# Attention scores of one bank as one product of 512 columns per row group, in an eight-core four-layer transformer kernel

## The chip, the cores and the metric

The kernel runs on the 8 cores of one Trainium2 chip. Each core takes one sequence of the batch, and the cores exchange nothing during the run. The time of a run is the time on the device of the slowest core, so a core that is not the slowest costs nothing. Before the change the median of three runs is 139.31 us (138.54 to 139.46). Lower is better.

The engines are named as in the profile: PE (the matrix engine; PEld is its loading of the stationary operand), DVE (vector), ACT (scalar), POOL (gpsimd), SP (the queue that issues most DMAs). The four score banks are four of the eight banks of PSUM, each 128 partitions by 512 f32.

## The reference, cut to what matters

x and ctx have shape (8, 128, 128). Four layers follow each other, each of cross-attention and a mixture of experts:

```python
x = x + _L0_xattn_ref(_layernorm(x, axis=-1), ctx_1024, ctx_1024, ...)
x = x + _L0_ffn_ref(_layernorm(x, axis=-1), ...)
...   # layers 1, 2, 3 in the same way; layer 3's attention has a self-attention and a dense block around it
```

In layers 0 to 2 attention has 16 heads of 8 features, in layer 3 it has 8 heads of 16. The scores of a head are the products of 128 query rows and 128 key rows over 8 (16) features, a mask is added, and a softmax over the keys follows. All data are f32.

## The kernel before, in words

**Heads in row groups.** The 128 rows of the transposed query qT fall into four groups of 32 rows, `group(j)` for j = 0 to 3. A group holds the features of four heads of 8 (layers 0 to 2) or of two heads of 16 (layer 3). DVE writes key_rows (spread_key, L484 to L495): slots(l) copies of the transposed keys side by side, 128 columns each, copy i with the rows of all heads but the i-th of each group set to zero. slots(l) is 4 in layers 0 to 2 and 2 in layer 3. A product of the 32 rows of group j of qT with the 32 rows and 128 columns of copy i of key_rows is then the score block of head i of group j, and it goes to columns 128i to 128i+127 of bank j (`score_bank[j]`).

**The order of PE's work around the scores.** PE's instructions stand in the order of the program. In attention(l) (L776) they are: the query, the masks (mask_scores and mask_turned, identity times a bf16 mask of 512 columns, L722 to L730), `scores(l)` (L732), one more mask, `turned_scores(l)` (L741: the same products with the operands exchanged, four or two per bank), `shift_scores` (L748: adds the negated maximum of each row, one bank after the other), then sums and mixes of the probabilities (L759, L763), the output projection and the feed-forward part. `scores` waits for key_rows and qT and raises the semaphore "scores" once, with its last product. DVE waits for it and takes the maximum of each of the four banks in turn (L523 to L525). ACT takes the exponentials of the turned banks (L363) as they become ready.

**What the program makes of a product.** Every f32 product of the program stands in the trace as two loads of the stationary operand (LDWEIGHTS) and two MATMUL passes, so scores(l) of 16 products has 32 MATMUL rows. All products of the program are recorded at line L695, inside the helper mm; they are told apart by their tiles (scores<-key_rows,qT).

**Transfers.** The experts' weights (20 MB with the rest) come through SP's queue and are on their way through most of the first 78 us. PE's program is one straight run of some 2750 instructions without a loop, and the instruction code itself is brought by DMA too (queue q8 of the profile).

Of the kernel before, what the change touches and what calls it, by code (L numbers as in the profile page):

```python
# [62 lines left out]
def build(nc, dram):  # L63
    with ExitStack() as stack:
        def sb(name, cols, dtype=F32):
            return stack.enter_context(nc.sbuf_tensor(name, [128, cols], dtype))[:, :]
# [3 lines left out]
        def sem(name):  # L70
            if name not in sems:
                sems[name] = stack.enter_context(nc.semaphore(name))
            return sems[name]
# [47 lines left out]
        qT = sb("qT", S)  # L121

        key_rows = sb("key_rows", 4 * S)
# [33 lines left out]
        score_bank = [stack.enter_context(nc.psum_tensor(f"scores{i}", [128, 512], F32))[:, :] for i in range(4)]  # L157
# [11 lines left out]
        def slots(l):  # L169
            return 4 if l < 3 else 2  # L170
# [4 lines left out]
        def group(j):  # L175
            return slice(32 * j, 32 * j + 32)
# [7 lines left out]
        def used(l, bank):  # L184
            return bank[:, 0:128 * slots(l)]
# [507 lines left out]
        def _(pe):  # L693
            def mm(out, left, right, start=False, stop=False):
                return pe.matmul(out, left, right, start=start, stop=stop, skip_group_check=True)  # L695
# [20 lines left out]
            def project(bank, weights, pair, moving):  # L716

                for j in range(4):
                    last = mm(bank[group(j), 0:128], weights[:, 32 * pair:32 * pair + 32],
                              moving[:, 128 * (4 * pair + j):128 * (4 * pair + j) + 128], start=(pair == 0), stop=(pair == 1))  # L720
                return last
# [10 lines left out]
            def scores(l):  # L732
                pe.wait_ge(sem("key_rows"), l + 1)
                pe.wait_ge(sem("qT"), l + 1)
                for i in range(slots(l)):
                    for j in range(4):
                        last = mm(score_bank[j][:, 128 * i:128 * i + 128], qT[group(j)],
                                  key_rows[group(j), 128 * i:128 * i + 128], start=(l == 3 and i == 0), stop=True)
                last.then_inc(sem("scores"), 1)

            def turned_scores(l):  # L741
# [40 lines left out]
            def attention(l):  # L782
# [22 lines left out]
                else:  # L805
# [6 lines left out]
                    pe.wait_ge(sem("q_raw"), 1)  # L812
                    mask_turned(0, 1)
                scores(l)
                if l == 0:
                    mask_turned(0, 2)
# [175 lines left out]
            for half, bank in enumerate((k_bank, q_bank)):  # L992
                pe.wait_ge(sem(f"load_x{half}"), 16)
                for b in range(4):
                    last = pe.transpose(bank[:, 128 * b:128 * b + 128], x_all[:, 4 * half + b], ident)
# [6 lines left out]
            for pair in range(2):  # L1002
                pe.wait_ge(sem("load_ctx_first" if pair == 0 else "load_ctx_second"), 16 + 16 * pair)
                last = project(k_bank, in0[:, K0:K0 + 64], pair, ctx_all)
                if pair == 1:
                    last.then_inc(sem("key"), 1)
                last = project(t_bank, in0[:, V0:V0 + 64], pair, ctx_all)
# [3 lines left out]
            for pair in range(2):  # L1011
                last = project(q_bank, q_weights, pair, xT_all)
# [16 lines left out]
            for c in range(DENSE_CHUNKS):  # L1029
                last = mm(score_bank[3][:, c:c + 1], dense[:, 128 * c:128 * c + 128], columns[:, N2:N2 + 1], start=True,  # L1030
                          stop=True)
# [24 lines left out]
            for c in range(DENSE_CHUNKS):  # L1056
                pe.wait_ge(sem("dense_odd") if c % 2 else sem("dense_even"), c // 2 + 1)
                at = 128 * (DENSE_CHUNKS + c)
                last = mm(q_bank[:, 0:128], hidden[0][:, 128 * c:128 * c + 128], dense[:, at:at + 128],
                          stop=(c == DENSE_CHUNKS - 1))  # L1060
# [145 lines left out]
```

## Time and profile before

| | |
|---|---|
| median of 3 runs | 139.31 us (138.54 to 139.46) |
| the profiled execution | 138.68 us |
| its span on the slowest core (core 1) | 136.5 us |
| spans of the 8 cores | 134.0 to 136.5 us |
| granted clock of PE, all cores | 1.0 |
| PE busy | 127.4 us (93%), 1346 passes |
| PE loads | 105.1 us (77%), 1346 |
| DVE, ACT, POOL busy | 46%, 35%, 15% |
| DMA busy | 9 tenths until about 78 us, then nearly none |

The time of an execution is its span plus what lies around it, here 138.68 - 136.5 = 2.18 us. "Busy" of PE includes overlapping passes, so 93% says that there is nearly always something on PE, not that it runs at its peak. "issue" in a row stands for time in which an engine waited for nothing that the profile shows.

### The profile page before, as it was taken

What the parts mean: (1) busy time and instruction counts of PE and PEld (TensorE: products, weight loads), DVE (VectorE), ACT (ScalarE), POOL (GpSimd) and SP (SyncE); (2) the same over time, 40 slices, a digit from 0 to 9 for tenths busy, and PEclk for the clock granted to TensorE, in tenths of its full rate; (3) what the DMA queues carried; (4) which work ended last, traced back from release to release, by engine and by line L of the source; (5) the groups of instructions that cost most, each with busy time, mean ns of one, the idle gap of its engine ahead of it and who ended that gap; (6) DMA issues with size and microseconds to landing.
All of it is one profiled execution on the core that took longest, in us unless ns stands there. A gap on an engine that the chain in (4) does not pass through costs nothing.

```text
span 136.5 us, 3325 instructions; the slowest of 8 cores (134.0 to 136.5 us)
## 1 busy us (share of the span) xinstructions
PE 127.4 (93%) x1346; PEld 105.1 (77%) x1346; DVE 63.4 (46%) x216; ACT 48.4 (35%) x119; POOL 20.5 (15%) x49
## 2 busy tenths in 40 slices
PE   6999999999999959999999999989999969999992
PEld 2466877899966846999999578879999627573992
DVE  1265355754554433664335453433123764545652
ACT  0350723322160632321134209165667315320440
POOL 7363002100001001220000100131000414123200
PEclk9999999999999999999999999999999999999999
DMA  2993198999999999999888700000000000000000
GB/s 72 264 258 121 23 234 267 275 308 331 327 344 351 317 330 335 309 338 339 316 260 262 268 5 0 5 2 0 0 5 0 0 0 0 5 0 0 0 0 19
DMA packets 7237, 21.46 MB, mean 157 GB/s; under 512 B 940, under 2 KB 2100, under 8 KB 7224
## 3 DMA queue, kind: packets, MB, share of 16 engines
q1 hardware_dynamic: 6784, 20.75, 48.0%
q10 hardware_dynamic: 440, 0.52, 1.3%
q8 instruction: 10, 0.16, 0.5%
q14 instruction: 3, 0.02, 0.1%
HBM read 21.20 MB, written 0.07 MB: 156 GB/s over the span
## 4 chain that ended last, share of the span: by engine, by line
PE 80%; DVE 9%; DMA 4%; issue 3%; POOL 1%; ACT 1%; DVEq 0%
PE scores L695 38%; PE key_bank L695 12%; PE query_bank L695 10%; PE max_bank L695 9%; DMA gates<-x_all_in 4%; PE turn_bank L695 3%; DVE stats L462 2%; PE key_bank L751 2%; PE max_bank L751 1%; PE turn_bank L751 1%; PE query_bank L751 1%; DVE x L619 1%; DVE hiddens L586 1%; POOL rstd_all L274 1%; DVE moments L472 1%
## 5 line engine op out<-in xcount | busy, mean ns | idle before, releaser
L695 PE MATMUL scores<-fT,experts 128*128 128x128 f32 x320 | 41.2, 277 | 0.3 <-DVE hiddens L586 0.3
L695 PEld LDWEIGHTS scores<-fT,experts 128*128 128x128 f32 x320 | 38.2, 192 | 0.6 <-DVE hiddens L586 0.5
L274 POOL TENSOR_TENSOR rstd<-moments,minus_half 128x1 f32<-128x1 f32 x10 | 5.5, 552 | 85.9 <-DVE moments L472 85.9
L391 ACT ACTIVATE gates<-scores 128x384 f32<-128x384 f32 (+1 forms) x16 | 8.7, 544 | 27.0 <-PE scores L695 27.0
L586 DVE TENSOR_TENSOR hiddens<-gates,scores 128x256 f32<-128x256 f32 (+1 forms) x32 | 11.0, 384 | 13.9 <-ACT gates L391 13.0
L695 PE MATMUL query_bank<-experts,hiddens 128*128 128x128 f32 x86 | 11.7, 275 | 0.0
L524 DVE TENSOR_REDUCE neg_max<-scores 128x4 f32<-128x512 f32 (+1 forms) x16 | 8.9, 616 | 4.8 <-PE scores L695 4.8
L399 ACT ACTIVATE hiddens<-scores,columns 128x128 f32<-128x128 f32 x32 | 9.0, 373 | 5.7 <-PE scores L695 5.7
L695 PE MATMUL max_bank<-experts,hiddens 128*128 128x128 f32 x78 | 10.8, 277 | 0.0
L695 PEld LDWEIGHTS query_bank<-experts,hiddens 128*128 128x128 f32 x86 | 10.6, 192 | 0.0
L695 PEld LDWEIGHTS max_bank<-experts,hiddens 128*128 128x128 f32 x78 | 9.7, 192 | 0.0
L363 ACT ACTIVATE probs<-key_bank 128x512 f32<-128x512 f32 (+1 forms) x4 | 2.2, 544 | 15.9 <-PE key_bank L751 15.9
L527 DVE RECIPROCAL sum_recip<-scores 128x128 f32<-128x128 f32 x4 | 3.8, 958 | 8.0 <-PE scores L695 8.0
L695 PE MATMUL key_bank<-experts,hiddens 128*128 128x128 f32 x52 | 7.1, 275 | 0.0
L619 DVE SCALAR_TENSOR_TENSOR x<-max_bank,share,x 128x128 f32<-128x128 f32 x12 | 4.2, 351 | 5.6 <-PE max_bank L695 5.4
L619 DVE SCALAR_TENSOR_TENSOR x<-query_bank,share,x 128x128 f32<-128x128 f32 x12 | 4.2, 350 | 4.9 <-PE query_bank L695 4.3
L695 PEld LDWEIGHTS key_bank<-experts,hiddens 128*128 128x128 f32 x52 | 6.5, 192 | 0.0
L695 PE MATMUL scores<-probs,value_blocks 128*32 128x128 f32 x112 | 5.0, 273 | 1.4 <-issue 1.4
L695 PE MATMUL query_bank<-idle 128*128 128x512 bf16 x20 | 6.3, 379 | 0.0
L695 PE MATMUL turn_bank<-idle 128*128 128x512 bf16 x13 | 5.0, 534 | 1.0 <-POOL idle L284 1.0
L695 PEld LDWEIGHTS scores<-key_rows,qT 32*128 32x128 f32 x112 | 3.6, 186 | 2.3 <-issue 2.3
L619 DVE SCALAR_TENSOR_TENSOR x<-key_bank,share,x 128x128 f32<-128x128 f32 x8 | 2.8, 351 | 5.1 <-PE key_bank L695 4.8
(260 smaller groups left out, 212.9 us busy)
## 6 DMA issues: line engine op xcount, KB each, us to landing
experts<-exp_in SPq DMA_DIRECT2D x8, 768.0 KB, 19.4
experts<-exp_in SPq DMA_DIRECT2D x8, 576.0 KB, 11.3
experts<-exp_in SPq DMA_DIRECT2D x8, 512.0 KB, 18.9
experts<-exp_in SPq DMA_DIRECT2D x8, 256.0 KB, 6.6
rows<-rows_in SPq DMA_DIRECT2D x1, 640.0 KB, 22.1
att<-att_in SPq DMA_DIRECT2D x2, 260.0 KB, 11.1
att<-att_in SPq DMA_DIRECT2D x1, 516.0 KB, 21.8
experts<-dense_in SPq DMA_DIRECT2D x1, 512.0 KB, 4.3
```

What stands on the lines that cost most here:

```text
L274: pool.tensor_tensor(rstd[n].unsqueeze(2), split3(moments[n], TILES[n])[:, :, 1:2], minus_half[:, 0:TILES[n]].unsqueeze(2), ALU.pow).then_ ...
L363: act.activation(prob_unit(l, j), used(l, turned_bank[j]), ACT.Exp).then_inc(sem("exp"), 1)
L391: act.activation(gate[e % 2][:, 0:n], score_bank[e % 2][:, 0:n], FUNCTION[l]).then_inc(sem("activated"), 1)
L399: act.activation(hidden[e % 2][:, part], plain_bank(l, e, c), FUNCTION[l], bias=columns[:, b1:b1 + 1] if l == 2 else 0.0).then_inc(sem(f"h ...
L462: last = dve.bn_stats(stats[n][:, TUPLES * b:TUPLES * b + 6], tile)
L472: last = dve.bn_aggr(moments[n][:, 2 * b:2 * b + 2], stats[n][:, TUPLES * b:TUPLES * b + TUPLES])
L524: dve.tensor_reduce(neg_max[:, 4 * j:4 * j + n], split3(used(l, score_bank[j]), n), AX.X, ALU.max, negate=True).then_inc(sem("max"), 1)
L527: chain(dve.reciprocal(sum_recip, sum_bank[:, 0:128]))
L586: dve.tensor_tensor(hidden[e % 2][:, part], gate[e % 2][:, part], score_bank[2 + i][:, 0:128 * chunks], ALU.mult).then_inc(sem(f"hidden{l} ...
L619: dve.scalar_tensor_tensor(x, down_bank[e % 3][:, 0:128], share[l][:, e:e + 1], x, ALU.mult, ALU.add).then_inc(sem("expert_added"), 1)
L695: return pe.matmul(out, left, right, start=start, stop=stop, skip_group_check=True)
L751: last = pe.matmul(turned_bank[j][:, 128 * i:128 * i + 128], neg_max[:, 4 * j + i:4 * j + i + 1].to_broadcast([128, 128]), ident, start=Fa ...
```

## The change

The loop over the slots i inside scores(l) goes. Each row group j gets one product of 128·slots(l) columns, which covers all copies of key_rows and fills the used part of bank j: 512 columns in layers 0 to 2, 256 in layer 3. The values written and the places where they go are the same. The number of products in scores(l) falls from 16 to 4 (layer 3: from 8 to 4). The flag `start`, which clears a bank's state in layer 3, was on the product of i = 0 and is on the only product now. Nothing else in the program changes.

```diff
             def scores(l):
                 pe.wait_ge(sem("key_rows"), l + 1)
                 pe.wait_ge(sem("qT"), l + 1)
-                for i in range(slots(l)):
-                    for j in range(4):
-                        last = mm(score_bank[j][:, 128 * i:128 * i + 128], qT[group(j)],
-                                  key_rows[group(j), 128 * i:128 * i + 128], start=(l == 3 and i == 0), stop=True)
+                for j in range(4):
+                    last = mm(used(l, score_bank[j]), qT[group(j)], key_rows[group(j), 0:128 * slots(l)],
+                              start=(l == 3), stop=True)
                 last.then_inc(sem("scores"), 1)
```

used(l, bank) is `bank[:, 0:128 * slots(l)]`.

## Rows read from the trace of the kernel before

**Rows 1.** The page: busy time by engine; the code's DMA queue.
```profile
PE 127.4 (93%) x1346; PEld 105.1 (77%) x1346; DVE 63.4 (46%) x216; ACT 48.4 (35%) x119; POOL 20.5 (15%) x49
...
q8 instruction: 10, 0.16, 0.5%
```
**Rows 2.** Spans and granted clocks of three of the cores.
```profile
core 1: 136.5 us, clock 1.000
...
core 4: 135.8 us, clock 1.000
core 5: 134.0 us, clock 1.000
```
**Rows 3.** The chain that ended last, core 1: start us, us, what.
```profile
11.07 1.17 PE scores L695 x32
...
42.22 1.17 PE scores L695 x32
...
48.62 1.44 issue
```
**Rows 4.** Timeline of PE, core 1, 42.1 to 43.4 us and 78.8 us.
```profile
42.22 1.17 PE L695 MATMUL scores<-key_rows,qT 32*128 32x128 f32 x32
43.33 0.39 PE L695 MATMUL turn_bank<-mask_own,ident 128*128 128x512 bf16 x1
...
78.83 0.94 PE L695 MATMUL scores<-key_rows,qT 32*128 32x128 f32 x22
```
**Rows 5.** Lines of PE by form: passes of the scores and a 256-column pass.
```profile
L695 PE MATMUL scores<-key_rows,qT 32*128 32x128 f32 x112 | 4.2, 284 | 1.0 <-DVE qT L514 0.7
...
L695 PE MATMUL query_bank<-att,centre 128*128 128x256 f32 x2 | 0.6, 380 | 0.0
```
**Rows 6.** Timeline: the 256-column pair; the chain: down products of six passes.
```profile
87.62 0.60 PE L695 MATMUL query_bank<-att,centre 128*128 128x256 f32 x2
...
30.19 0.67 PE key_bank L695 x6
```
**Rows 7.** Timeline of PE, core 1, around the gap at 48.6 us.
```profile
47.80 0.82 PE L695 MATMUL scores<-probs,value_blocks 128*32 128x128 f32 x21
50.06 0.41 PE L695 MATMUL scores<-probs,value_blocks 128*32 128x128 f32 x3 [1.44 <-issue]
```
**Rows 8.** The same place on core 3, then on core 5.
```profile
49.33 0.41 PE L695 MATMUL scores<-probs,value_blocks 128*32 128x128 f32 x3 [0.79 <-issue]
...
47.17 0.84 PE L695 MATMUL scores<-probs,value_blocks 128*32 128x128 f32 x24
```
**Rows 9.** DMA queues: core 1 47.7-47.9, core 3 47.0-47.2, core 5 45.2-45.4.
```profile
q8 instruction: 1, 0.02, 28.1%
...
q8 instruction: 1, 0.02, 28.7%
...
q8 instruction: 1, 0.02, 30.1%
```
**Rows 10.** The chain on core 4, then on core 5: the scores of layers 0 to 2.
```profile
12.05 1.17 PE scores L695 x32
43.19 1.17 PE scores L695 x32
...
78.17 1.17 PE scores L695 x32
...
10.44 1.17 PE scores L695 x32
41.59 1.17 PE scores L695 x32
...
76.36 1.17 PE scores L695 x32
```
**Rows 11.** Windows, core 1: us, busy (count) by engine, clock, DMA share, GB/s.
```profile
67.14:79.84 12.70, 12.53 (x125) 10.89 (x124) 5.08 (x15) 3.35 (x5) 0.55 (x1) 1.00 0.73 237
...
42.65:50.06 7.41, 5.97 (x138) 4.92 (x131) 3.44 (x5) 3.35 (x5) 0.00 (x0) 1.00 0.99 329
...
50.05:57.20 7.15, 6.91 (x50) 5.71 (x50) 3.02 (x12) 1.49 (x5) 1.26 (x2) 1.00 0.97 321
...
12.70:18.60 5.90, 5.90 (x129) 5.01 (x132) 3.34 (x6) 3.35 (x5) 0.22 (x1) 1.00 0.30 70
```

## The prediction

> **What bounds the kernel now.** I read the page, the spans of the cores, the chain that ended last, PE's timeline around the scores, and last the same places on other cores. The page gives PE as busy for 93% of the span [rows 1]: any gap in PE, and any shortening of its stream ahead of a wait of DVE or ACT, is a candidate. The spans differ by 2.5 us although the cores do the same work at the same clock [rows 2]. The chain places the scores of layers 0 and 1 on it, and has a piece called "issue" of 1.44 us at 48.62 us [rows 3]. The scores are what the change edits; the "issue" piece is what I think it moves.
>
> Start with where cores part. On core 5 the scores of layers 0, 1 and 2 start at 10.44, 41.59 and 76.36 us, on core 4 at 12.05, 43.19 and 78.17 [rows 10], on core 1 at 11.07, 42.22 and 78.83 [rows 3, 4]. From layer 0 to layer 1 it is 31.14 or 31.15 us on all three. From layer 2 to the end it is 136.5 - 78.83 = 57.67, 135.8 - 78.17 = 57.63 and 134.0 - 76.36 = 57.64 [rows 2]. Only the stretch from layer 1 to layer 2 differs: 34.77 on core 5, 34.98 on core 4, 36.61 on core 1. So a core's span is its first start (set by the opening loads) plus a constant plus something that happens once, between 42 and 79 us, and costs core 1 1.84 us, core 4 0.21 and core 5 nothing.
>
> The timeline shows it: in the middle of the 24 passes of the last mix of layer 1, where the program has no wait, PE stands still for 1.44 us on core 1 [rows 7] and 0.79 on core 3, while core 5 runs the same 24 passes through in 0.84 us [rows 8]. What arrives just before PE resumes is a packet of PE's code: on core 1 it starts within 47.7 to 47.9 us and PE resumes at 50.06, on core 3 within 47.0 to 47.2 and 49.33, on core 5 already within 45.2 to 45.4 [rows 9]. That is 2.2 to 2.3 us from packet to resumed work both times. The page's ten packets hold 0.16 MB [rows 1], 16 KB each, for some 2700 instructions of PE: one per about 256. A quiet stretch between two packets counts 125 passes and 124 loads [rows 11], which agrees. The 256 instructions ahead of the stall reach back to about 42.65 us: 138 passes and 131 loads, with the DMA engines busy at a share of 0.99 [rows 11]. So I read: near 42.65 us PE enters a block of code, the next block is asked for, the request waits behind expert weights, and this dense stretch uses up its 256 instructions in about 6 us on an undelayed core. The quiet stretch took 12.7.
>
> The Trainium skill's "Advanced Engine Details and Errata", ISA Cache, says that code is held in lines of 16 KB, 256 instructions, and that there are only two of them. The packets and the resume times of this trace agree.
>
> **The change, part by part.** *Fewer, wider passes.* The scores of layer 1 are 32 passes in 1.17 us [rows 4], against a mean length of 284 ns each [rows 5]: the four row groups run beside each other, eight steps of four. A step costs 0.67 / 6 = 0.112 us, what a pass of 128 columns costs alone [rows 6]; 8 x 0.112 = 0.89, and 0.28 is start and tail. A pair of 256-column passes lasts 0.60 us at 0.38 a pass, so they start 0.22 (0.218) apart [rows 6, 5]. By (0.218 - 0.112) / 128 a column costs 0.83 ns and a pass carries 5 ns of its own. A 512-column pass is then 0.218 + 256 x 0.00083 = 0.431 us, two steps 0.86 against 0.89: 0.03 us gained in each of layers 0 to 2, and in layer 3 2 x 0.218 = 0.436 against 4 x 0.112 = 0.447, 0.01. Sum 0.10 us. It is on the chain: behind the last product stand DVE's four maxima, and on PE the mask and the turned scores, which set shifts, exponentials and sums; all start that much earlier. Bounds: the gain can't pass the 5 ns x 6 steps plus the mask's handover, 0.05 us a layer; on the other side no row has row groups at over 128 columns, and the loss ends with groups one after another, rival 3. I take the row with 128 columns, because it has this operand shape and four groups, and the step there is no longer than for one group alone.
>
> *The loads.* Each of layers 0 to 2 loses 24 loads, layer 3 loses 8. They lie beside passes of other groups; I cost them at nothing, because a step of four groups with its loads is as long as one pass alone [rows 4, 6].
>
> *The code moves.* A product is four instructions (two loads, two passes). Layers 0, 1 and 2 lose 12 products each, 48 instructions, layer 3 loses 4, 16. Block borders stay at every 256th instruction, so the border now at the stall falls 96 instructions later in the work: past 50 passes and 50 loads, about 57.2 us on core 1 [rows 11], 55.4 without its lost time. The border that sends the request was at 42.65; 48 instructions of layer 0 and 48 of these scores lie ahead, so it comes about 96 later too, at the end of the turned scores, 44.7 us. Between them lie 55.4 - 44.7 = 10.7 us, where core 1 needed 50.06 - 42.65 = 7.4 with the DMA as busy. No stall is left. Other borders: the first pair, 48 instructions later, spans 12.7 to 18.6 us, 5.9 us, with the DMA at 0.30 [rows 11], so its packet should be there in 3 us; the later ones lie in feed-forward stretches or after 79 us, when nothing else is loaded.
>
> **The sum.** Core 1 loses 1.84 + 0.10 and ends at 134.6. Now core 4 is the slowest: 135.8 - 0.21 - 0.10 = 135.5 us. With 2.18 around the span that is 137.7 against 138.68 profiled, 1.0 us less. The median of the runs, 139.31, lies 0.63 above the profiled execution. If that is a longer stall, it goes too, and 137.7 stands; if it is a later first start, it stays, 138.3. I can't tell and forecast the middle, **138.0 us**.
>
> **Rivals.** *1. The stall stays or reappears* (0.18). The wait isn't for the packet, or the moved borders open one elsewhere, as in layer 0's dense 5.9 us. For: three cores are a small sample, and packet and resume are 2.2 us apart without a row that joins them. Against: both resumes follow their packets by the same time. Then only the products' gain is left, 139.31 - 0.10 = 139.2.
>
> *2. Row groups share something at width* (0.06): four groups run beside each other, but slower than one. No row prices it; I set it a tenth of the way from side by side (one pass long) to one after another (four), 1.3: 0.56 us in place of 0.43, so 1.12 - 0.89 = 0.23 us in each of three layers and 2 x 0.284 - 0.447 = 0.12 in layer 3, 0.8 lost where 0.1 was gained, 138.0 + 0.9 = 138.9. Against: the step of four groups is 0.112 [rows 4, 6]. The Trainium skill's "TensorE: Matmul & The Clock Gate", Measured speedup vs the span model, reports a factor of 3.07 for four row tiles of 512 columns; as an estimate that is a stretch of 4 / 3.07 = 1.30 and the same 138.9.
>
> *3. Slower: passes of one product hold up the next group* (0.05). Each product is two passes over the same group. If the second pass has to wait and nothing passes it, a group's first pass overlaps only the second of the group before: 5 steps instead of 2. 5 x 0.431 - 0.89 = 1.27 us in three layers, 5 x 0.218 - 0.447 = 0.64 in layer 3, 4.4 in all, 138.1 + 4.4 = 142.5. It decides from a stage of 1.6 us upwards. Against: at 128 columns the same order would make 20 steps of 32 passes, 2.2 us, and they take 1.17 [rows 4].
>
> **The numbers.** My forecast has 0.70. It spreads over 137.2 (first starts as on core 3 or 1, half a us earlier than core 4's) to 138.6. A change under 1%, 1.39 us, is about what a measurement of this kernel can't tell from none; 1% faster is 137.92, just under the middle of my forecast, which gives 0.42 to faster and 0.28 to within. Rivals 1 and 2 lie within 1% and add 0.24; rival 3 and 0.01 for things unthought of are slower. Faster 0.42, same 0.52, slower 0.06. The range 137.2 to 139.3 takes in rivals 1 and 2 and leaves out rival 3 and the edges.
>
> **What would show it.** The page should have 1266 passes and 1266 loads. The scores of layer 1 should be eight passes in 1.14 us, not 1.4 or 2.4. No core should have an "issue" gap in the mix of layer 1, and from the scores of layer 1 to those of layer 2 all cores should take 34.7 us; then the spread of the spans is that of the first starts, about 1.6 us. A gap at another place of equal size, or a packet of q8 that lands 2.2 us before PE resumes, would show rival 1. What would make me wrong most easily is a first start of the slowest core unlike this trace's.

## The result, and the profile after

The changed kernel takes 137.35 us (median of 4 runs, 137.24 to 137.82), the kernel before 139.18 us in the same comparison (138.54 to 139.46). The ratio is 0.988, with a 95% interval of 0.984 to 0.992: faster by 1.2%. On another chip, as a kernel of the second set of experiments below, its ratio was 0.992 (0.990 to 0.995). So the gain is about 1%. Which side of 1% it falls on probably depends on how late the cores of that chip were before; no trace of the kernel before was kept on the other chip, so this is not shown. Executions in which the cores of a die were granted a lower clock are left out of all ratios, and of h1_256_columns below too few are left for one.

The page of the changed kernel, slowest core, then its list of lines:

```profile
span 135.0 us, 3165 instructions; the slowest of 8 cores (134.3 to 135.0 us)
...
PE 127.6 (95%) x1266; PEld 103.7 (77%) x1266; DVE 63.5 (47%) x216; ACT 48.3 (36%) x119; POOL 20.6 (15%) x49
...
q8 instruction: 10, 0.16, 0.5%
...
L695 PE MATMUL scores<-key_rows,qT 32*128 32x512 f32 (+1 forms) x32 | 4.1, 583 | 1.2 <-DVE qT L514 0.7
```

80 passes and 80 loads are gone against [rows 1], as counted: 12 + 12 + 12 + 4 products with two of each. PE's busy time has not fallen (127.4 before, 127.6 now). A moment in which several passes overlap counts once in it, so the width of the passes is not the reason. What went is idle time: 136.5 - 127.4 = 9.1 us before and 135.0 - 127.6 = 7.4 now, 1.7 us less, and a stall is idle time. Busy time alone would have said that nothing was gained.

The spans of the cores now lie within 0.7 us instead of 2.5:

```profile
core 0: 135.0 us, clock 1.000
core 1: 134.3 us, clock 1.000
...
core 6: 135.0 us, clock 1.000
```

The timeline of PE on core 0 shows the scores of layer 1 and the mask behind them, to be read beside [rows 4]:

```profile
42.61 1.14 PE L695 MATMUL scores<-key_rows,qT 32*128 32x512 f32 x8
43.68 0.39 PE L695 MATMUL turn_bank<-mask_own,ident 128*128 128x512 bf16 x1
```

Eight passes in 1.14 us stand where 32 passes took 1.17. The mask starts 1.07 us after the scores' start; before it was 43.33 - 42.22 = 1.11.

The place where three cores of before were compared [rows 7, 8] is now passed without a pause. This is core 7 in the last mix of layer 1; the first number is the start, the second the length:

```profile
47.47 0.84 PE L695 MATMUL scores<-probs,value_blocks 128*32 128x128 f32 x24
```

And the chain of core 7 has the scores of layers 0 to 2 at:

```profile
10.80 1.14 PE scores L695 x8
...
41.92 1.14 PE scores L695 x8
...
76.67 1.14 PE scores L695 x8
```

From layer 0 to layer 1 it is 31.12 us (31.14 or 31.15 before), from layer 1 to layer 2 34.75. On the other seven cores, read from the starts of the same two stages, the second interval is 34.74 or 34.75 as well; before it was 34.77 to 36.61 [rows 3, 4, 10]. The packet of code that fell between 45.2 and 47.8 us before now starts within 47.2 to 48.5 on the eight cores, and another one follows at 57 to 58 us. Nothing waits for either. The first of them starts 5.1 to 6.4 us after the scores of layer 1, later than on most cores of before (3.4 to 5.6). What changed is when PE needs it. Counting loads, passes and waits in the trace of core 1, the 960th and the 1216th instruction of PE, one block of 256 apart, started at 42.7 and 50.4 us before, the second just behind the stall; they now start at 44.5 and 55.1, where the forecast had 44.7 and 55.4.

The gain of the profiled execution, 138.68 - 137.26 = 1.42 us, comes apart as follows, from the slowest core of before (core 1) to the slowest of after (core 0). The 1.84 us that core 1 lost between layers 1 and 2 are gone. The products gave about 0.03 us in each of the three long intervals and 0.01 after the last, 0.10 in all. Against this, core 0 starts its first scores at 11.49 us where core 1 had 11.07 [rows 3], 0.42 us later, and the time around the span is 2.26 us in place of 2.18. The sum, 1.84 + 0.10 - 0.42 - 0.08 = 1.44, is the gain to within rounding. The first start is not the change's doing; it is set by the opening loads of that execution. It also matters for the forecast, which took over core 4's start of 12.05 us [rows 10]: no core of the changed kernel started that late.

### The profile page after: what moved, and what is told of

Read it like the earlier page. It is cut to its first block, busy times and chain, and to the rows that moved or that the text cites. A ratio compares the mean times of both kernels' runs of the same rounds, so it can differ in the third digit from the quotient of the medians.

```text
span 135.0 us, 3165 instructions; the slowest of 8 cores (134.3 to 135.0 us)
## 1 busy us (share of the span) xinstructions
PE 127.6 (95%) x1266; PEld 103.7 (77%) x1266; DVE 63.5 (47%) x216; ACT 48.3 (36%) x119; POOL 20.6 (15%) x49
## 4 chain that ended last, share of the span: by engine, by line
PE 86%; DVE 7%; issue 2%; ACT 1%; POOL 1%; DVEq 0%; ACTq 0%; POOLq 0%
PE scores L695 40%; PE key_bank L695 12%; PE query_bank L695 10%; PE max_bank L695 9%; PE turn_bank L695 7%; PE key_bank L750 2%; PE query_bank L750 1%; PE max_bank L750 1%; PE turn_bank L750 1%; DVE x L619 1%; DVE hiddens L586 1%; DVE fT L553 1%; PE key_bank L994 1%; PE turn_bank L924 1%; PE turn_bank L973 0%
## 5 line engine op out<-in xcount | busy, mean ns | idle before, releaser
L695 PE MATMUL scores<-key_rows,qT 32*128 32x512 f32 (+1 forms) x32 | 4.1, 583 | 1.2 <-DVE qT L514 0.7
```

## The experiments

All intervals below run from the start of the scores of one layer to the start of the next. They are what the theory speaks about; a run's time has the first start of its slowest core in it as well.

### Narrow products in layer 1 alone (e1_narrow1)

Against the kernel before:

```diff
-                for i in range(slots(l)):
+                if l in (0, 2, 3):
+                    for j in range(4):
+                        last = mm(used(l, score_bank[j]), qT[group(j)], key_rows[group(j), 0:128 * slots(l)],
+                                  start=(l == 3), stop=True)
+                for i in range(0 if l in (0, 2, 3) else slots(l)):
                     for j in range(4):
                         ...   # the product of 128 columns, as before
```

> One product per row group in layers 0, 2 and 3, the sixteen products of before in layer 1. PE's code is 112 instructions shorter than before's, 48 of them ahead of layer 1's attention. Theory (a late block of code): the border that stalled falls 48 instructions later, in the routing of layer 1, the request for it at about 43 us, the need at about 52 us, some 9 us apart where the slowest core needed 7.7; no stall. From the scores of layer 1 to those of layer 2 every core takes 34.77 us; the time is that of the changed kernel plus 0.03, about 137.4. Rival (layer 1's own scores are what was slow): layer 1 to layer 2 still spreads from 34.8 to 36.6, time about 139.1.

It took 137.47 us, ratio to before 0.990 (0.984 to 0.996). The chain of core 4:

```profile
11.11 1.14 PE scores L695 x8
42.22 1.17 PE scores L695 x32
...
77.00 1.14 PE scores L695 x8
```

34.78 us from layer 1 to layer 2, and 34.77 or 34.78 on all eight cores. Layer 1's scores are those of before, at 1.17 us, and nothing stalls. The 48 instructions missing in layer 0 are enough.

### The same with 48 instructions put back (e2_narrow1_pad48)

```diff
+                # in layer 0's experts, two waits (they make one instruction) ahead of each of the first 48 products
+                pe.wait_ge(sem("ident"), 1)
```

> The kernel e1_narrow1 with 96 waits on a semaphore long since raised, ahead of products of layer 0's experts; they make 48 more instructions of PE there and nothing else. Theory: they hide behind the matmuls (layer 0 to layer 1 stays 31.12 us), and put both borders back on the very instructions where before has them, in the scores of layer 1 and in the last mix of layer 1. The stall is back: layer 1 to layer 2 spreads over 34.8 to 36.6 us by core, an issue gap of up to 1.4 us in that mix, time about 139.1. Rival (the gain is the products' own): same as e1_narrow1, 137.4.

138.41 us, ratio 0.996 (0.992 to 0.999), against 137.47 without the waits. The chain of core 0, and PE's timeline there:

```profile
10.44 1.14 PE scores L696 x8
...
41.56 1.17 PE scores L696 x32
...
47.96 0.90 issue
...
77.63 1.14 PE scores L696 x8
```

```profile
47.13 0.83 PE L696 MATMUL scores<-probs,value_blocks 128*32 128x128 f32 x21
48.86 0.41 PE L696 MATMUL scores<-probs,value_blocks 128*32 128x128 f32 x3 [0.90 <-issue]
```

The code queue of that core within 46.5 to 46.6 us, 2.3 us before PE resumes:

```profile
q8 instruction: 1, 0.02, 54.9%
```

The waits cost nothing where they stand: layer 0 to layer 1 is 41.56 - 10.44 = 31.12, as without them. The stall is back to the pass: after 21 of the 24 passes of that mix, as in [rows 7]. From layer 1 to layer 2 this core takes 36.07 us, and the eight cores take 35.16 to 36.07, none the 34.77 of a core that doesn't wait. The time came out lower than the 139.1 I expected. The before of this chip took 138.53 and not 139.18, and e4_wide23 below, which has before's code up to the stall, lost at most 1.25 us on it (36.02 - 34.77) where core 1 had lost 1.84; so the cores of this chip were less late. This pair is the cleanest proof of the cause: one kernel, the same work in the same order, 48 instructions without effect added some 17 to 26 us earlier, and PE stops again. It stops at the same instruction as before: counted from the start of PE's program (loads, passes and waits), the 22nd pass of that mix begins at about the 1208th instruction in before, in e2_narrow1_pad48 and in e4_wide23, which stall there, and at the 1159th in e1_narrow1, which does not.

### The kernel before with quiet DMA engines (e3_quiet)

```diff
             for p in range(4):
+                if p == 2:
+                    sp.wait_ge(sem("mix"), 2)
                 for e in (2 * p, 2 * p + 1):
                     sp.dma_start(expert(1, e), dram["exp1"][e])...
```

> The kernel before, all sixteen products, all borders of the code as they were; only the loads of the last four experts of layer 1 are held back on SP's queue until the last mix of layer 1 is done, so that little is on its way from about 44 to 49 us. Theory: the request for the block of code no longer waits behind weights, its packet starts by 44.5 us, no stall; layer 1 to layer 2 takes 34.77 us on all cores if the held-back experts still come in time (by about 57 us, needed from 64), time about 137.5. Rival 1 of the prediction (the wait is not for that packet, or its delay does not come from the weights): the stall stays, 139.2.

137.71 us, ratio 0.995 (0.991 to 0.998). Core 1's windows (us, busy and count by engine, clock, DMA share, GB/s), the code queue within 43.2 to 43.4 us, and the chain:

```profile
42.20:44.50 2.30, 2.25 (x61) 1.93 (x65) 1.02 (x2) 0.00 (x0) 0.00 (x0) 1.00 0.09 34
44.50:48.50 4.00, 4.00 (x95) 3.45 (x88) 1.89 (x4) 3.02 (x5) 0.00 (x0) 1.00 0.00 0
```

```profile
q8 instruction: 1, 0.02, 27.9%
```

```profile
11.11 1.17 PE scores L697 x32
42.25 1.17 PE scores L697 x32
...
77.03 1.17 PE scores L697 x32
```

The DMA share in this stretch is 0.09 and then 0.00, where it was 0.99 [rows 11]. The packet starts about 1.1 us after the scores, at 43.3 us, where it started 5.6 us after them (47.8 against 42.22). Layer 1 to layer 2 is 34.77 or 34.78 on all eight cores. Products and borders are those of before, so the lateness of the packet, and with it the stall, comes from the weights ahead of it. The remedy isn't free. The interval from layer 2 to layer 3 grows from 33.69 to 33.83, 33.83 and 33.99 us on cores 3, 7 and 5. This is the same stall at another place. The held-back weights now fill the DMA engines in layer 2's attention (a share of 0.96 to 1.03 from 77.5 to 84.0 us on core 5, where before had at most 0.03). A packet of code starts there within 81.3 to 81.5 us, and 2.4 us later, at 83.84, PE goes on at about the 1980th instruction, three blocks of 256 behind the first place. Layer 2's attention was as dense in before and lost nothing, with no weights on their way.

### Wide products in layers 2 and 3 only (e4_wide23)

The edit is that of e1_narrow1 with `l in (2, 3)`.

> One product per row group in layers 2 and 3 only. The code ahead of layer 1's attention is before's, so both borders of the stall stay where they are. Theory: the stall stays, 0.04 us gained by the products, time about 139.1, layer 1 to layer 2 spreading from 34.8 to 36.6 by core. Rival (products make the gain, layer by layer): about four ninths of the gain of the whole change, 138.4.

138.84 us, ratio 1.002 (0.998 to 1.005): no gain that can be measured. Core 0 stalls:

```profile
42.37 1.17 PE scores L695 x32
48.77 0.85 issue
...
78.39 1.14 PE scores L695 x8
```

36.02 us from layer 1 to layer 2, 34.92 to 36.02 on the eight cores. The wide products behind the stalled place are there, and by the intervals they are worth 0.04 us by themselves.

### The changed kernel again, and two paddings of the kernel before (f2_after, f1_before_pad144, f3_before_pad48)

The three ran with each other on one chip. The paddings are the waits of e2_narrow1_pad48, four (two instructions) ahead of each of the 72 products of layer 0's experts, or two (one instruction) ahead of each of the first 48.

> The changed kernel again, on the same chip as the kernels of this set, for a pair. Both theories: a time near 137.3 to 137.5; layer 1 to layer 2 34.75 us on every core.

137.47 us, ratio 0.992 (0.990 to 0.995); every core 34.74 or 34.75.

> The kernel before with its sixteen products and 144 more instructions of PE (waits already met) between the products of layer 0's experts. Theory: they cost nothing where they stand (layer 0 to layer 1 stays 31.15), and they move the borders: the request to about 34 us, in a feed-forward stretch, the need to about 45 us, 10.9 us apart in place of 5.9. No stall on any core, layer 1 to layer 2 34.77 us. The time is the changed kernel's plus the products' 0.10 us: 137.5, ratio to f2_after 1.000 to 1.002. Rival (the gain is the products' own): 138.5 or more, like before.

139.84 us, ratio 1.011 (1.006 to 1.016): **a miss**. The chain of core 7:

```profile
10.57 1.17 PE scores L696 x32
44.01 1.17 PE scores L696 x32
...
78.78 1.17 PE scores L696 x32
```

From layer 1 to layer 2 it takes 34.77, and so do all cores, to 0.01: the borders are out of harm's way and the stall is gone, with sixteen products a stage. But layer 0 to layer 1 takes 33.44 instead of 31.15. Two waiting instructions ahead of every product are not hidden here: the 144 cost 2.3 us, 16 ns each in the mean, and PE falls behind product by product through layer 0's experts, at no single place. The time says slower, the interval says that the theory holds; this kernel alone couldn't tell a reader which.

> The kernel before with 48 more instructions of PE in layer 0's experts. Theory: the request comes at about 39.9 us, the need at about 47.1, 7.2 us apart where before has 5.9, so 1.3 us of each core's lateness is taken up. Cores that lost up to 1.3 us lose nothing, one that lost 1.84 loses about 0.5; layer 1 to layer 2 spreads over 34.8 to 35.3, the time is 137.7 to 138.0. Rival (any shift of the code does it, or none): no spread at all, or before's.

137.79 us, ratio 0.996 (0.992 to 1.000). The chain of core 1:

```profile
11.56 1.17 PE scores L696 x32
42.72 1.17 PE scores L696 x32
...
77.49 1.17 PE scores L696 x32
```

31.16 and 34.77 us: these waits are hidden, and no core stalls (34.77 to 34.79 on all eight). The kernel before plus 48 instructions that do nothing is 0.4% faster than the kernel before, just at the edge of the interval; the intervals between the scores show it without doubt. I had expected up to 0.5 us of lateness to be left. That was too little credit: the packet of core 1 starts within 44.3 to 44.5 us here, 3.4 us sooner than the latest one of before, while I had moved the request by 2.1. On the eight cores it starts 0.8 to 1.7 us after the scores, where before had 3.5 to 5.6. Why it waits so much less is open.

### Group by group (g1_group_by_group)

```diff
-                for i in range(slots(l)):
-                    for j in range(4):
+                for j in range(4):
+                    for i in range(slots(l)):
                         last = mm(score_bank[j][:, 128 * i:128 * i + 128], ...)
```

> The sixteen products of before in another order: all four of row group 0, then of group 1, 2 and 3 (layer 3: two of each). Same instructions, same borders of the code. This asks what rival 3 of the prediction asked, how far the groups run beside each other when the passes of one group stand behind each other in the program. If each group takes its own passes as they come, the stage stays near 1.17 us. If a waiting pass holds up those behind it, a group's passes run alone but for its first: near 4 x 7 x 0.112 + 0.4 = 3.5 us a stage, 2.3 us more in each of three layers and some 1.1 in layer 3, about 146.5.

146.61 us in a single execution. Most of its cores were granted a clock of 0.965 to 0.988; core 3 had 1.000 and a span of 139.7 us, so I read core 3. Its chain, then its timeline in layer 3:

```profile
11.27 2.79 PE scores L695 x32
44.03 2.79 PE scores L695 x32
...
80.42 2.79 PE scores L695 x32
```

```profile
115.73 0.75 PE L695 MATMUL scores<-key_rows,qT 32*128 32x128 f32 x16 [0.75 <-DVE qT L514]
```

The stage takes 2.79 us in place of 1.17, and neither answer of the expectation is right: not "each group takes its own" (1.17), and not "alone but for the first" (3.5). Going by the starts of its passes, with eight passes of a group in a row PE begins a second stream of passes beside the fifth pass of the first, and then runs about two groups at a time. With four passes of a group in a row (layer 3) all four groups start within 0.05 us and the stage takes 0.75 us against 0.73 in the good order. So, as I infer from these starts, PE looks past three waiting passes of one group and not past seven. That the time agreed with my 146.5 is chance: on core 3 the stages add 1.62 us each, 4.9 in all, and the time was set by a core with a clock of 0.965.

### Two products of 256 columns (h1_256_columns)

```diff
+                for i in range(0, slots(l), 2):
+                    for j in range(4):
+                        last = mm(score_bank[j][:, 128 * i:128 * i + 256], qT[group(j)],
+                                  key_rows[group(j), 128 * i:128 * i + 256], start=(l == 3), stop=True)
```

> Two products of 256 columns per row group in layers 0 to 2, group after group within each half, layer 3 as changed. The code ahead of layer 1's last mix is 64 instructions shorter than before's. Theory: a stage is 4 steps of 0.218 us and 0.28, 1.15 us, between 1.17 and 1.14; the request for the block comes at about 43.4 us and the need at about 53, so no stall; layer 1 to layer 2 34.76 us on all cores, time 137.4 to 137.6, within 0.1% of the changed kernel. Rival (row groups share something that grows with width): the stage is well off that line between 1.17 and 1.14.

There is no ratio for this kernel; its profiled execution took 137.31 us. Core 0:

```profile
41.67 1.15 PE L695 MATMUL scores<-key_rows,qT 32*128 32x256 f32 x16
```

1.15 us, between 1.17 for 128 columns and 1.14 for 512. Layer 1 to layer 2 is 34.75 on all cores.

## Why the prediction was right, and where its numbers were off

**The fewer, wider passes.** Right in size. 0.03 us a layer was forecast from [rows 5, 6], and the intervals shortened by 0.02 to 0.03 each, the rest by 0.01. In h1_256_columns later passes of a group start 0.216 us apart, against the 0.218 of the forecast. The bound on the other side, row groups that don't run beside each other at over 128 columns, didn't come true: the stage of 1.14 us is the forecast one.

**The loads.** They were costed at nothing, and the count of 80 fewer loads left no other trace.

**The code moves.** Shown, from four sides: take 48 instructions out ahead of the place and the stall goes (e1_narrow1), put them back and it returns (e2_narrow1_pad48), leave all instructions alone and clear the DMA engines, and it goes (e3_quiet), leave the front of the program alone and it stays (e4_wide23). The prediction had three cores and no row that joined packet and stall. All eight cores of before have one:

| core | packet's start after the scores of layer 1, us | layer 1 to layer 2 beyond 34.77, us |
|---|---|---|
| 2 | 3.45 | 0.01 |
| 5 | 3.64 | 0.00 |
| 4 | 3.78 | 0.21 |
| 7 | 4.15 | 0.43 |
| 6 | 4.26 | 0.70 |
| 0 | 4.53 | 0.75 |
| 3 | 4.96 | 1.19 |
| 1 | 5.59 | 1.84 |

The later the packet, the longer the loss, and a core whose packet comes by about 3.7 us loses nothing. The "issue" row understates the loss by 0.40 us (1.44 against 1.84, 0.79 against 1.19), and core 4, which lost 0.21, has no such row at all, so the interval is the better measure.

That the request comes 256 instructions ahead is not seen in any row; it is inferred from the count, and the borders it gave forecast e1_narrow1, e2_narrow1_pad48 and f3_before_pad48 in the right direction each time. How many blocks PE holds at once no run shows either; the packets agree with their size and with a request one block ahead. How much of the 2.2 us from the packet's start to PE's resumption is its transfer and how much comes after is open.

**The sum.** The median came out 0.65 us lower than the forecast, 137.35 against 138.0, near the lower end of the range of 137.2 to 139.3. Two terms were mis-sized. The first is the slowest first start. The forecast carried core 4's 12.05 us over and reached 137.7 for the profiled execution; it took 137.26, with a slowest first start of 11.49 (11.75 in f2_after). The last sentence of the prediction names this as what would make it wrong most easily. But "half a us earlier than core 4's" for cores 1 and 3 misreads the rows: core 1 starts at 11.07, a whole us earlier. For the same reason the spans spread over 0.7 us and not over the forecast 1.6. The second is the 0.63 us by which the median of before lay above its profiled execution. I gave half of it to first starts, which stay. After the change the median lies only 0.09 above the profiled execution, so most of the 0.63 went; whether it was stalls is open, as the other executions of before have no trace. The chances leaned the wrong way too: 0.52 for a gain under 1% and 0.42 for more, where 1.2% was measured here and 0.8% on the other chip.

**The rivals.** Rival 1 (the stall stays or reappears) fell with the 34.74 and 34.75 us of the eight cores, and its doubt about the packet with e3_quiet. That a stall can reappear elsewhere is real, though: e3_quiet has it in layer 2. Rival 2 (a stretch of 1.3 at width) would have given stages of 1.40 us; they are 1.14, and 1.15 at 256 columns. The factor 3.07 for four row tiles of 512 columns in the Trainium skill's "TensorE: Matmul & The Clock Gate", Measured speedup vs the span model, is not this kernel's: two steps in 1.14 - 0.28 = 0.86 us are four groups at the price of one. Rival 3 (passes hold up the next group) named a real behaviour with the wrong point from which it decides. g1_group_by_group shows it at eight passes of a group in a row; the change puts two in a row, which is as many as the order before had.

**What the change is worth.** Of about 1 us, the products themselves give 0.10. The rest is where the borders of the code lie, and 48 idle instructions give the same stall-free interval. In times they gave 0.68 of 1.00 us: 137.79 us for f3_before_pad48 and 137.47 for the change, against 138.47 for before on the same chip. The intervals account for 0.10 of the 0.32 between the two. Part of the rest may be the clock: on core 7 of the profiled execution of f3_before_pad48, granted 0.987 in the mean, the part from layer 3's scores to the end took 25.02 us in place of 23.97.

## What to carry to other kernels

An "issue" gap of PE in the middle of a run of products without a wait, at the same instruction on some cores and of a different length on each, is worth a look at the code's DMA queue: a dense stretch of 256 instructions behind a queue full of weights can run out of code. Any edit that adds or removes PE instructions ahead of it moves it, so compare intervals between fixed points on all cores before crediting an edit with the time. Fewer instructions for the same columns also makes a stretch less dense, which should help wherever the borders fall; no run here separates this from the moved borders. Holding transfers back can move the stall to the place where they run instead. Products of different row groups belong next to each other; up to four passes of one group in a row did no harm here, and eight did.

## What the runs showed of the hardware

- The packet of a block of PE's code that had to wait behind weights started 5.6 us after the scores at the latest in the kernel before, and 1.1 us after them with the DMA engines nearly idle (share 0.09). PE resumed 2.2 to 2.5 us after the packet's start on every stalled core (50.06 after 47.8, 49.33 after 47.1, 48.86 after 46.5; 83.84 after 81.4 in e3_quiet).
- Before the change 256 instructions ahead of the stalled place took 5.9 us on a core that didn't wait (42.0 to 47.9 on core 5, counted in the trace); where the padding of f3_before_pad48 put the two borders 7.2 us apart, no core stalled.
- Four row groups of 32 rows run at the price of one: the same scores took 1.17, 1.15 and 1.14 us in products of 128, 256 and 512 columns of f32.
- PE starts another group's pass ahead of waiting ones of the group before, past three of them (0.75 us for 16 passes in layer 3) but not past seven (2.79 us for 32 passes in place of 1.17).
- 48 added wait instructions between the products of layer 0's experts, one per product, cost nothing; two per product cost 2.3 us over 72 products.
